# Softmax weights back to edge layout on TensorE, rows scaled before the transposes

## The diff under test

The weights no longer go through device memory. At the end of `softmax_weights` TensorE transposes them back to edges on partitions, and ScalarE and VectorE copy them over the logits in `edge`. The logarithm, the last subtraction and the exponential are split into two parts of 512 and 384 columns; the first scans wait for two of the four logit copies; the memsets of `chain` come first; the index arithmetic of the first layer on GpSimd moves from `messages` to `softmax_weights`. In `messages`, VectorE scales two tiles of a group and GpSimd the other two, each row by its four weights, into four rows side by side; TensorE does eight transposes a group into two banks; ScalarE copies the 1024 columns from PSUM. Lags grow by one or two rounds. In the last layer the addition of the constant moves to GpSimd, onto the reloaded rows, which have four buffers; VectorE keeps one addition.

```diff
@@ -696,13 +695,7 @@
 
         got_mem.close()
 
-        def load_alpha(sp, alpha_of, alpha_in, k):
-            for half in range(2):
-                heads = alpha_rows.rearrange("(n half) e -> half n e", half=2)[half, :, bass.ds(k * GE, GE)]
-                sp.dma_start(alpha_of[k % len(alpha_in)][half * D:(half + 1) * D],
-                             heads.unsqueeze(0).broadcast_to([D, 2, GE])).then_inc(alpha_in[k % len(alpha_in)], 16)
-
-        def softmax_weights(l, alpha_of, alpha_in):
+        def softmax_weights(l):
...
@@ -758,9 +787,7 @@
                             v.scalar_tensor_tensor(out=leaky[:, n, b].rearrange("p (s h) -> p s h", h=H), in0=of, scalar=SLOPE,
                                                    in1=of, op0=ALU.mult, op1=ALU.max).then_inc(leaky_ready, 1)
                     keep_q, stop_q = gates[:, 0], gates[:, 1]
-                    v.wait_ge(logit_ready, 4)
-                    for n, start in enumerate((-BIG, 0.0)):
-                        link(v.memset(chain[:, n], start))
+                    v.wait_ge(logit_ready, 2)
...
@@ -783,6 +810,7 @@
 
                     local(stop_q, ALU.add, ALU.max, -BIG, logit[:, 0])
                     v.wait_ge(scanned, 2)
+                    v.wait_ge(logit_ready, 4)
                     link(v.tensor_tensor(both, fwd[:], rev[:], ALU.max))
...
-                    for side in range(2):
-                        link(v.scalar_tensor_tensor(out=both, in0=reach[:, 0, side], scalar=carry[:, side:side + 1], in1=both, op0=ALU.mult, op1=ALU.add))
-                    v.sem_inc(denominator, 1)
-                    v.wait_ge(log_ready, 1)
-                    v.tensor_tensor(logit[:, 0], logit[:, 0], fwd[:], ALU.subtract).then_inc(shifted, 1)
+                    link(v.scalar_tensor_tensor(out=both, in0=reach[:, 0, 0], scalar=carry[:, 0:1], in1=both, op0=ALU.mult, op1=ALU.add))
+                    for cols in parts:
+                        v.scalar_tensor_tensor(out=both[:, cols], in0=reach[:, 0, 1, cols], scalar=carry[:, 1:2], in1=both[:, cols],
+                                               op0=ALU.mult, op1=ALU.add).then_inc(denominator, 1)
+                    for n, cols in enumerate(parts):
+                        v.wait_ge(log_ready, n + 1)
+                        v.tensor_tensor(logit[:, 0, cols], logit[:, 0, cols], fwd[:, cols], ALU.subtract).then_inc(shifted, 1)
+                    v.wait_ge(alpha_t, 2)
+                    link(v.tensor_copy(*alpha_tiles(1)))
...
-                    s_.wait_ge(denominator, 1)
-                    s_.activation(fwd[:], both, ACT.Ln).then_inc(log_ready, 1)
-                    s_.wait_ge(shifted, 3)
-                    s_.activation(logit[:, 0], logit[:, 0], ACT.Exp).then_inc(alpha_q, 1)
-                    s_.wait_ge(alpha_q, 1)
-                    for h in range(2, H):
-                        s_.dma_start(alpha_rows[h].rearrange("(s c) -> s c", c=CE), logit[h:Q:H, 0]).then_inc(alpha_stored, 16)
+                    for n, cols in enumerate(parts):
+                        s_.wait_ge(denominator, n + 1)
+                        s_.activation(fwd[:, cols], both[:, cols], ACT.Ln).then_inc(log_ready, 1)
+                    for n, cols in enumerate(parts):
+                        s_.wait_ge(shifted, n + 3)
+                        s_.activation(logit[:, 0, cols], logit[:, 0, cols], ACT.Exp).then_inc(alpha_q, 1)
+                    s_.wait_ge(alpha_t, 1)
+                    s_.activation(*alpha_tiles(0), ACT.Copy).then_inc(alpha_ready, 1)
+                    s_.wait_ge(alpha_ready, 1)
...
+                    for n, tiles in enumerate((range(GE // P), range(GE // P, CT))):
+                        t.wait_ge(alpha_q, n + 1)
+                        for m, b in enumerate(tiles):
+                            last = t.transpose(bank[3 + n][:, m * Q:(m + 1) * Q], logit[:, 0, b * P:(b + 1) * P], ident[0:Q, 0:Q])
+                        last.then_inc(alpha_t, 1)
...
+                SHARE = 2
...
+                    def scale(k, g, s, turn):
+                        pool.wait_ge(scaled_in_psum, at(k, back=2))
+                        mine = slice(TPG * g + SHARE, TPG * g + TPG)
+                        pool.tensor_tensor(scaled[:, s, SHARE:], edge[:, mine, 0:D].unsqueeze(2).broadcast_to([P, TPG - SHARE, H, D]),
+                                           inner(edge[:, mine, D:ROW], [P, TPG - SHARE, H, D]), ALU.mult).then_inc(pool_scaled, 1)
+
+                    def add_const(k, g, s, turn):
+                        pool.wait_ge(x_in[k % 4], k // 4 * 16 + 16)
+                        pool.sem_inc(pool_paced, 1)
+                        pool.tensor_tensor(x_again[:, k % 4], x_again[:, k % 4], const_row[:].unsqueeze(1).broadcast_to([P, TPG, D]), ALU.add).then_inc(x_ready, 1)
+
+                    pipelined(pool, ((0, scale),) + (((2, add_const),) if last_step else ()), lead=5)
...
-                    pipelined(sp, ((0, next_alpha), (1, load), (4, save), (2, load_x)))
+                    pipelined(sp, ((1, load), (1, load_x), (5, save)), lead=5)
...
                     def scale(k, g, s, turn):
-                        v.wait_ge(alpha_in[k % len(alpha_in)], k // len(alpha_in) * 32 + 32)
-                        v.wait_ge(source_in_psum, at(k))
-                        v.wait_ge(message_ready, at(k, back=2))
-                        v.tensor_tensor(scaled_t[:, s], bank[6 + s].unsqueeze(1).broadcast_to([P, 2, GE]), alpha_of[k % len(alpha_in)][:],
-                                        ALU.mult).then_inc(scaled_ready, 1)
+                        v.wait_ge(scaled_in_psum, at(k, back=2))
+                        mine = slice(TPG * g, TPG * g + SHARE)
+                        v.tensor_tensor(scaled[:, s, 0:SHARE], edge[:, mine, 0:D].unsqueeze(2).broadcast_to([P, SHARE, H, D]),
+                                        inner(edge[:, mine, D:ROW], [P, SHARE, H, D]), ALU.mult).then_inc(scaled_ready, 1)
 
...
                         here = bank[4 + s][:, 0:TPG * width].rearrange("p (t w) -> p t w", w=width)
-                        v.tensor_tensor(rows[:, s], here, const_row[:].unsqueeze(1).broadcast_to([P, TPG, D]), ALU.add).then_inc(rows_ready, 1)
-                        v.wait_ge(rows_ready, at(k))
-                        v.wait_ge(x_in[s], turn * 16 + 16)
-                        v.tensor_tensor(rows[:, s], rows[:, s], x_again[:, s], ALU.add).then_inc(x_added, 1)
+                        v.tensor_tensor(rows[:, s], here, x_again[:, k % 4], ALU.add).then_inc(x_added, 1)
 
                     v.memset(wide[0:D, 0:1], 0.0).then_inc(sp_paced, 1)
-                    pipelined(v, ((0, scale), (1, scan)) + (((2, stage),) if last_step else ()))
+                    pipelined(v, ((0, scale), (3, scan)) + (((5, stage),) if last_step else ()), lead=5)
...
-                    def twice(k, g, s, turn):
-                        s_.wait_ge(source_in_psum, at(k, back=2))
-                        s_.activation(source[:, s].rearrange("p t (n f) -> p t n f", n=2),
-                                      edge[:, bass.ds(g * TPG, TPG), 0:D].unsqueeze(2).broadcast_to([P, TPG, 2, D]), ACT.Copy).then_inc(source_ready, 1)
+                    def take(k, g, s, turn):
+                        s_.wait_ge(scaled_in_psum, at(k))
+                        s_.wait_ge(message_ready, at(k, back=2))
+                        s_.activation(scaled_t[:, s], banks[:, 6 * s:6 * s + 2], ACT.Copy).then_inc(taken, 1)
...
-                    pipelined(s_, ((0, twice),) + (() if last_step else ((3, stage),)))
+                    pipelined(s_, ((1, take),) + (() if last_step else ((4, stage),)), lead=5)
...
                     def transpose(k, g, s, turn):
-                        t_.wait_ge(source_ready, at(k))
-                        t_.wait_ge(scaled_ready, at(k, back=2))
-                        for t in range(TPG):
-                            last = t_.transpose(bank[6 + s][:, t * P:(t + 1) * P], source[:, s, t], ident[:])
-                        last.then_inc(source_in_psum, 1)
+                        t_.wait_ge(scaled_ready, at(k))
+                        t_.wait_ge(pool_scaled, at(k))
+                        t_.wait_ge(taken, at(k, back=2))
+                        for pair in range(2):
+                            for t in range(TPG):
+                                last = t_.transpose(bank[6 * s + pair][:, t * P:(t + 1) * P], scaled[:, s, t, 2 * pair:2 * pair + 2].rearrange("p m f -> p (m f)"), ident[:])
+                        last.then_inc(scaled_in_psum, 1)
 
                     def message(k, g, s, turn):
-                        t_.wait_ge(scaled_ready, at(k))
+                        t_.wait_ge(taken, at(k))
...
-                    pipelined(t_, ((0, transpose), (1, message), (2, next_rows)))
+                    pipelined(t_, ((1, transpose), (4, next_rows), (2, message)), lead=5)
...
```

(159 more changed lines are left out.)

98 lines of the change are left out of this document (5 added, 93 removed).

## The program it belongs to

```python
def _gat_layer(h, src_e, dst_e, W, al, ar, b):      # D = 64, H = 4
    fs = (h @ W).reshape(N_NODES, H, D)
    el = jnp.einsum('nhd,hd->nh', fs, al)
    er = jnp.einsum('nhd,hd->nh', fs, ar)
    e = jax.nn.leaky_relu(el[src_e] + er[dst_e], NEG_SLOPE)
    m = jax.ops.segment_max(e, dst_e, num_segments=N_NODES)
    ex = jnp.exp(e - m[dst_e])
    denom = jax.ops.segment_sum(ex, dst_e, num_segments=N_NODES)
    alpha = ex / denom[dst_e]
    msg = alpha[:, :, None] * fs[src_e]
    rst = jax.ops.segment_sum(msg, dst_e, num_segments=N_NODES)
    return (rst + b.reshape(1, H, D)).sum(axis=1)
```

## The kernel as it stood

| what | value |
|---|---|
| time, median of 3 runs | 2823.66 us (2821.55 to 2831.92) |
| profiled execution, its own time | 2822.55 us |
| span of its trace | 2820.7 us |
| mean granted TensorE clock | 0.771 |
| busy share | PE 66%, DVE 75%, ACT 38%, POOL 50% |
| stretch 1050 to 1140 us (`messages` of the second layer): busy us | PE 76.52, DVE 77.01, ACT 27.46, POOL 0.00; granted clock 1.00; DMA share 0.83 |
| stretch 1950 to 2040 us (`messages` of the last layer): busy us | PE 67.62, DVE 86.87, ACT 15.77, POOL 0.00; granted clock 1.00; DMA share 0.90 |
| stretch 1380 to 1455 us (ends with `softmax_weights` of the third layer) | granted clock 0.50 |
| last layer, 1970 to 2000 us: weight multiplies on DVE | 9, mean 1217 ns |
| an addition of 128x256 on DVE there (L969, L972) | mean 425 ns |
| 128x512 tensor_tensor elsewhere | DVE (L1779) mean 691 ns, POOL (L1789) mean 1275 ns |
| activation on ACT in `messages` | 128x512 (L985) mean 624 ns, 128x272 (L992) mean 397 ns |
| load of one group's weights, `alpha_of<-alpha_rows` | 392 loads of 256 KB, 4.2 us from issue to landing |

### One profiled run, no edit

One profiled execution on the slowest core, in us unless ns is written; L12 is line 12 of the kernel. 1 busy time (PEld: TensorE's weight loads), 2 busy tenths in 40 slices (PEclk: granted clock), 3 DMA queues, 4 the chain that ended last, 5 costly groups with the idle time before them and its releaser, 6 DMA issues. The chain is left out here.

```text
span 2820.7 us, 38108 instructions
## 1 busy us (share of the span) xinstructions
PE 1868.4 (66%) x10670; PEld 1344.0 (48%) x10670; DVE 2127.8 (75%) x3725; ACT 1058.0 (38%) x2340; POOL 1403.7 (50%) x1455
## 2 busy tenths in 40 slices
PE   2665545378788558799738889937779993111586
PEld 1554544255465335466425556525546662000585
DVE  5776676678887478788568888658988896777597
ACT  0433333222343122234112233212126666665486
POOL 6777777210477600277710077730037774777333
PEclk9666666589877579878559977659999996555798
DMA  2444434188454158555228745308853331222474
GB/s 71 130 132 115 114 106 114 54 208 225 128 147 115 29 136 229 149 140 147 56 71 228 199 120 145 86 20 230 234 145 86 83 87 38 68 75 81 161 237 162
DMA packets 393480, 359.65 MB, mean 128 GB/s; under 512 B 182252, under 2 KB 291113, under 8 KB 393252
## 3 DMA queue, kind: packets, MB, share of 16 engines
q1 hardware_dynamic: 344660, 305.79, 38.8%
q0 software_dynamic: 43904, 48.80, 8.7%
q10 hardware_dynamic: 4708, 2.62, 0.4%
HBM read 234.97 MB, written 126.09 MB: 128 GB/s over the span
## 5 line engine op out<-in xcount | busy, mean ns | idle before, releaser
L1075 POOL DMA_INDIRECT edge<-table,row_of_source x588 | 556.8, 947 | 726.7 <-POOLq L851 548.4
L1307 POOL DMA_INDIRECT edge<-table,row_of_x x196 | 187.5, 957 | 282.8 <-POOLq L851 221.6
L961 DVE TENSOR_TENSOR_SCAN wide<-keep,wide,banks 64x256 f32<-64x256 uint8 x392 | 290.2, 740 | 8.6 <-DMA keep<-keep_row 0.9
L950 DVE TENSOR_TENSOR scaled_t<-banks,alpha_of 128x1024 f32<-128x1024 f32 x196 | 239.7, 1223 | 72.1 <-DMA alpha_of<-alpha_rows 67.4
L1123 PEld LDWEIGHTS banks<-w_edge_full,wide 128*128 128x128 f32 x1176 | 207.8, 265 | 116.0 <-issue 102.3
L1214 ACT ACTIVATE wide<-h_new 64x512 f32<-64x512 f32 x147 | 92.6, 630 | 445.6 <-DVE h_new L1161 439.5
L1021 PEld LDWEIGHTS banks<-w_row,wide 128*128 128x128 f32 x1568 | 189.8, 191 | 146.0 <-DVE wide L961 145.4
L1013 PE MATMUL banks<-scaled_t,w_heads 128*64 128x256 f32 x1568 | 218.5, 401 | 56.7 <-DVE scaled_t L950 55.1
L1021 PE MATMUL banks<-w_row,wide 128*128 128x68 f32 (+1 forms) x1568 | 217.3, 282 | 58.2 <-DVE wide L961 53.9
L1116 PE MATMUL banks<-wide,w_row 128*64 128x512 f32 x294 | 230.6, 880 | 28.9 <-DVE h_new L1161 18.0
L1123 PE MATMUL banks<-w_edge_full,wide 128*128 128x72 f32 x1176 | 216.8, 347 | 48.7 <-DVE self_logit L1171 48.7
(11 more groups left out here) (291 smaller groups left out, 4292.3 us busy)
## 6 DMA issues: line engine op xcount, KB each, us to landing
alpha_of<-alpha_rows SPq DMA_DIRECT2D x392, 256.0 KB, 4.2
node_rows<-x_out SPq DMA_DIRECT2D x97, 256.0 KB
wide<-node_rows SPq DMA_DIRECT2D x48, 512.0 KB, 3.8
table<-chain_rows SPq DMA_DIRECT2D x147, 136.0 KB
table<-rows SPq DMA_DIRECT2D x147, 136.0 KB, 3.1
nodes<-in_x_dram SPq DMA_DIRECT2D x97, 128.0 KB, 2.9
table<-x_out SPq DMA_DIRECT2D x97, 128.0 KB
out_dram<-n_soft SPq DMA_DIRECT2D x48, 256.0 KB, 2.2
```

The source lines that it names most:

```text
L950: v.tensor_tensor(scaled_t[:, s], bank[6 + s].unsqueeze(1).broadcast_to([P, 2, GE]), alpha_of[k % len(alpha_in)][:], ALU.mult).then_inc(sc ...
L961: v.tensor_tensor_scan(out=wide[0:D, bass.ds(first + 1, HALF_E)], data0=keep[:, s, half * HALF_E:(half + 1) * HALF_E], data1=bank[2 + s][h ...
L1075: pool.indirect_dma_start(out=edge[:, at_tile], out_offset=None, in_=tables[l], in_offset=bass.IndirectOffsetOnAxis(ap=row_of_source[:, at ...
L1307: pool.indirect_dma_start(out=edge[:, tile, 0:D], out_offset=None, in_=tables[l], in_offset=bass.IndirectOffsetOnAxis(ap=row_of_x1[:, tile ...
```

## On the chip

Change in run time: -2.7%.

| | before | after |
|---|---|---|
| time, median | 2822.1 us (2821.36 to 2832.72, 8 runs) | 2748.42 us (2746.4 to 2752.37, 8 runs) |
| ratio | | 0.9731, 95% interval 0.9717 to 0.9744 |
| profiled execution, its span | 2822.55 us, 2820.7 us | 2747.74 us, 2745.9 us |
| mean granted clock | 0.771 | 0.766 |
| busy: PE, DVE, ACT, POOL | 66, 75, 38, 50% | 71, 74, 42, 66% |

The mean granted clock hardly moved, and the span is 74.8 us shorter. Where they went is read from the timelines: the scans of `messages` (line 961 before, 981 after) from the start of the first to the end of the last, and the stretches between them.

A forecast was written before the change was run, and what follows sets the result against it. TensorE was to replace VectorE as the bound of the message stages, at about 2.85 us a group. Savings of 22 us (three layers), 24 (last layer) and 18 (between stages) sum to 64, giving 2760 us, range 2718 to 2808.

The forecast's parts named there:

- the new bound: In the message stages TensorE replaces VectorE as the bound, at about 2.85 us a group.
- three terms of the sum: Savings of 22 us in the first three layers' messages, 24 in the last layer's and 18 between the stages: 64 us.
- the third, the time between the stages: From softmax to messages and around it, 4 to 5 us saved a step, 18 us in all.
- VectorE's wait for the weights in the first three layers: In the old message stages, about 0.4 us of each 3.0 us group is a wait for the weights' load.
- VectorE's overload in the last one: In the last layer's messages VectorE also makes two additions of 0.425 us, giving 3.33 us a group before the change.
- bursts of matmuls to overlap at their ends: In the new message stages TensorE's bursts overlap, so a group costs about 0.94 + 0.95 + 0.95 = 2.85 us.
- The strongest case against: Bursts in messages don't overlap: 3.25 us a group plus gaps, three steps lose 44 us, about 2848 us; no separate chance.
- Forecast were 22 us: Messages of the first three layers: 0.15 us saved in each of 147 groups.
- Forecast were 24 us: Messages of the last layer: 0.48 us saved in each of 49 groups.
- the new order of the softmax: Between the stages, splitting the logarithm and waiting for two logits instead of four save 2 to 3 us a step.
- half of the gain lost to a longer pipeline: Between the stages, the deeper pipeline fills at half clock and drains later, giving back half.
- its half of the scaling 1.28 us: In messages, GpSimd's half of the multiply takes about 1.28 us and does not bind.

## Afterwards

### Why the prediction was right, and where its sizes were off

2760 us (2718 to 2808) was forecast and 2748.4 measured. The direction, the mechanism and the new bound were right. Two of the three terms of the sum were taken too small, and the third, the time between the stages, came out close partly by luck.

**The main cause** is that VectorE's wait for the weights in the first three layers and VectorE's overload in the last one both went, and that TensorE, which took their place as the bound, needs less than either did: over the scans of 49 groups an average of 2.82 us a group in all four layers, against 2.98 to 3.01 in the first three and 3.43 in the last. That makes 56 of the 74.8 us of the span. The rest came between the stages.

**The wait for the weights.** The prediction put the 3.0 us of a group in the first three layers down to VectorE's work and some 0.4 us of wait for the load. With the loads alone left out of the old kernel its scans of these layers took 49.8 us less, 0.34 us a group, while the multiply took 1225 ns against 1224. So the wait was on the path, at nearly the forecast size. In the changed kernel the traffic in such a stage fell from 229 GB/s to 61.

**TensorE as the bound.** The prediction took the bursts of matmuls to overlap at their ends and summed 0.94 + 0.95 + 0.95 us (which is 2.84; it says 2.85) a group with eight transposes for four. Only the 0.94 was read from a row; the other two distances were assumed to be like it. The trace has 1.02 from the messages to the transposes, then 0.93 and 0.93, 2.88 us together, and TensorE busy 90.00 of 90 us. As the profile models the ends of matmuls, a full TensorE alone would not show the bound; the following runs do. With four transposes left out again a group took 2.45 us and the kernel 2684.1 us, so in the first three layers the transposes lie on the path of the new kernel; with all scaling put on VectorE these layers stayed at 138.1 to 138.3 us, so neither VectorE's nor GpSimd's work does. In the last layer VectorE is busy 84.14 of 90 us beside the full TensorE, and there four transposes fewer gave only 1.8 us. The strongest case against, bursts that don't overlap and 3.25 us a group, did not come.

**What the first three layers gained.** Forecast were 22 us, measured 26.1. The steady group was no cheaper than forecast, 2.88 us against 2.85; but the prediction multiplied by 49 groups, and the scans of a layer span only 48 distances, of which the first and the last are short, so that the average is 2.82. The gain is the difference of two larger numbers: 49.8 us of wait for the load went, and 23.6 came back, as the average of 2.82 us a group that TensorE sets exceeds the 2.64 to 2.68 of the old order of work without the loads.

**The last layer.** Forecast were 24 us, measured 30.0. This is the term that was most mis-sized: the prediction took 3.33 us a group from the count of nine groups in 30 us, and a count of whole groups in so short a stretch is coarse. From one multiply to the next it is 3.48 us, as in these rows of the kernel before, and the 49 groups took 168.14 us, 3.43 on average:

```profile
1972.66 1.22 DVE L950 TENSOR_TENSOR scaled_t<-banks,alpha_of 128x1024 f32<-128x1024 f32 x1
1973.79 1.51 DVE L961 TENSOR_TENSOR_SCAN wide<-keep,wide,banks 64x256 f32<-64x256 uint8 x2
1975.34 0.42 DVE L969 TENSOR_TENSOR rows<-banks,const_row 128x256 f32<-128x256 f32 x1
1975.80 0.42 DVE L972 TENSOR_TENSOR rows<-rows,x_again 128x256 f32<-128x256 f32 x1
1976.14 1.22 DVE L950 TENSOR_TENSOR scaled_t<-banks,alpha_of 128x1024 f32<-128x1024 f32 x1
```

VectorE was full there with the multiply, two scans and two additions, and the loads cost only 1.5 us. With the whole scaling and the second addition put back on VectorE the layer took 165.3 us and the kernel 2778.5 against 2750.9 us; with the scaling alone put back the layer took 151.6 us. So GpSimd's half of the scaling is worth 13.5 us, and its addition of the constant 13.7 once the scaling is back on VectorE; the addition by itself was not put back.

**Between the stages.** Forecast were 18 us, with 2 to 3 us a step from the new order of the softmax and half of the gain lost to a longer pipeline; the parts that aren't scans gave 18.7. With the softmax steps put back in the old order each of the last three layers was some 3.5 us longer there and the kernel took 2761.3 us, so this step was taken too small. The way back over TensorE instead of memory brought the first scan 2.3 to 3.5 us closer to the exponential. In the third layer the first weighting of rows came 2.5 us after the exponential instead of 8.4, and the longer pipeline gave 3.6 of these 5.9 us back (from there to the first scan 7.0 us against 3.4). Over four layers the traces have 11.2 us for the steps (three layers of 3.5 and a first one of 0.7) and 11.4 us for the way back, which no run tried by itself. Against them stand the opening stage, which ended 2.7 us later in this trace (536.12 against 533.39), and 1.2 us that were not traced. The change does not touch that stage: in the trace of the old kernel with most loads left out it ended as late, at 536.74. Without this the parts that aren't scans would have given some 21 us, so the nearness to 18 is in part luck.

**GpSimd.** The prediction gave its half of the scaling 1.28 us, from another stage. It takes 2.01 us in the steady stage of the first three layers. That costs nothing at 2.88 us a group, as taking it away from GpSimd left these layers at 138.1 to 138.3 us.

### What to carry to other kernels

A stage that waits for a load in front of its fullest engine gains, once the load is gone, only what lies between its time now and that of the next bound: add up each engine's work in a group, for TensorE by the distance from burst to burst (2.88 us here) and not by the bursts' lengths (3.18), and take the largest sum as the estimate of the new time. Work moved off an engine pays only where that engine is the bound: half of the scaling moved to GpSimd was worth 13.5 us in the last layer and nothing in the other three. And the recovery here is not complete: in the first three layers 23.6 of the 49.8 us that the loads had cost were lost again to TensorE with its extra transposes.

### What the runs showed of the hardware that was not expected

In these traces GpSimd and VectorE slow each other when both read operands from SBUF. With four of the eight transposes left out, GpSimd's half of the scaling ran beside VectorE's scans, whose values come from PSUM, met VectorE's half only in its last 0.16 us, and took 1.04 us:

```profile
1055.54 1.04 POOL L927 TENSOR_TENSOR scaled<-edge 128x512 f32<-128x512 f32 x1 [1.40 <-PE banks L1025]
1056.42 0.71 DVE L970 TENSOR_TENSOR scaled<-edge 128x512 f32<-128x512 f32 x1
```

In the changed kernel VectorE's half fell into it and it took 2.01 us, as in these lines of the changed kernel's timeline; VectorE's own half took 0.66 us, no more than the 0.71 above:

```profile
1081.30 2.01 POOL L927 TENSOR_TENSOR scaled<-edge 128x512 f32<-128x512 f32 x1 [0.87 <-PE banks L1025]
1081.74 0.66 DVE L970 TENSOR_TENSOR scaled<-edge 128x512 f32<-128x512 f32 x1
```

It also goes the other way. With all scaling on VectorE, a multiply that began 0.05 us after GpSimd's addition in the last layer took 1.76 us, one that did not meet it 1.21 (over 90 us of that layer a mean of 1405 ns, and 1216 ns with the addition on VectorE too):

```profile
1943.19 0.73 POOL L932 TENSOR_TENSOR x_again<-x_again,const_row 128x256 f32<-128x256 f32 x1 [0.92 <-DMA x_again<-x_dst]
1943.24 1.76 DVE L969 TENSOR_TENSOR scaled<-edge 128x1024 f32<-128x1024 f32 x1
...
1946.82 1.21 DVE L969 TENSOR_TENSOR scaled<-edge 128x1024 f32<-128x1024 f32 x1
```

And it cost time on the path where the index arithmetic was moved beside the first softmax: seven logit operations and two subtractions of VectorE that took 1.38 and 2.09 us before took

```profile
538.27 2.33 DVE L787 SCALAR_TENSOR_TENSOR leaky<-self_logit 128x112 f32<-128x112 f32 x7
551.45 2.77 DVE L821 TENSOR_TENSOR logit<-logit,leaky 112x896 f32<-112x896 f32 x2
```

while GpSimd worked, and the first layer's softmax got only 0.7 us shorter (31.64 to 30.90 us up to the exponential's end) where the other three got 3.5. With the steps in the old order and the arithmetic in its new place it took 33.08 us, so moving the arithmetic cost 1.4 us there; that the contention also takes the rest of the missing 2.7 us from the new order is not shown. The Trainium skill, SBUF — State Buffer, section "Who interferes with whom", says that a VectorE instruction with two SBUF inputs contends with a GpSimd instruction that reads SBUF, and that the order of issue decides which of the two is blocked. The second case agrees with both, as VectorE began second and grew by 0.55 us, and the third agrees that the two contend; in the first the records have GpSimd's instruction start 0.44 us earlier and still be the one that gets longer, by 0.97 us, so which one gives way isn't settled by these traces, in which GpSimd's spans are rough.

A burst of eight float32 transposes of 128x128 took 1.09 us at granted clock 1.00, one transpose 280 ns, and their starts lie (1.09 - 0.28) / 7 = 0.12 us apart. The Trainium skill, TensorE: Matmul & The Clock Gate, section "Part 4: PE-mode transpose", has about 275 ns for a bf16 transpose of 128x128 inside a kernel; the float32 ones of this trace took 280 ns. What a group pays is the distance from start to start: with four transposes left out a group was 0.43 us shorter, 0.11 us for each.
